# P x V moved behind seven projection matmuls, and VectorE's order of scaling and masking turned round

## The chip, the cores and the metric

One Trainium2 chip, eight NeuronCores. Every core runs the same program on its own 1024 tokens. The metric is the time of one execution in microseconds on the device, taken on the slowest of the eight cores.

## What is computed

One transformer layer with the layer norms behind the residual sums: grouped-query attention with a sliding window of 1024, 32 query heads over 8 key and value heads, then a linear layer with one of four LoRA ranks chosen for each token. Cut to what matters:

```python
q, k, v = rope(x @ wq), rope(x @ wk), x @ wv          # 2 x 4096 tokens, 4096 features
scores  = where(allowed, q k^T * sm_scale, -max)      # allowed: j <= i and j > i - 1024
x = layernorm(x + (softmax(scores) v) @ wo)
r = argmax(softmax(x @ gate_w.T + gate_b))            # which of the ranks 8, 16, 32, 64
x = layernorm(x + x @ W.T + b + x @ A[:rank].T @ B[:, :rank].T)
```

## The kernel before

A core owns 1024 tokens and recomputes keys and values of the 1024 tokens ahead of them (the halo). Each engine runs its own straight program; semaphores, written out by hand, are the only order between engines, and within an engine the order of the source holds. TensorE (PE) does the matmuls, ScalarE the evictions from PSUM and the exp, VectorE rope, masks, scaling and sums, SyncE (SP) issues the transposes by DMA, GpSimd (POOL) the loads, in one queue.

**Start.** Five "quads" of projections (`quad`, line 232), eight jobs of 128 features x 512 tokens each, one PSUM bank for each job. Quads 0 and 1 are keys, 2 and 3 values of the halo, quad 4 the first heads of the core's own tokens. A job is evicted by ScalarE (`evict`, line 421) into one of two raw buffers, and a key or query job is then rotated by VectorE (`rope`, line 499). The eviction of job n waits until the rope of job n-2 is done, and bank b of the next quad until its job is evicted (line 245). VectorE begins with a wait for the three cast tables: cos and sin of the halo, cos and sin of the own tokens, and the edge mask (line 496). They lie in POOL's queue behind all four weight chunks of quad 1 (lines 654 to 659).

**Attention.** 256 units: 16 steps of two heads x 8 tiles of 128 queries, the head changing fastest. Unit u has 128 queries x 1152 keys. For each unit PE issues `scores(u)` (4 matmuls), in odd units from the fifth on `av((u-5)//2)` (P x V of a pair of units, 9 matmuls, one PSUM area beside the scores), and then 12 matmuls of the remaining projections (`filler`; 7 in the last 32 units, and from unit 240 on 7 matmuls of the output projection, `wo_partial`). The order is in lines 327 to 334. Lines that hold it together:

- `scores(u)` waits for exp(u-2), as it writes the same half of PSUM, and in even units for the copy of the last av (lines 293 and 298).
- `mask_max(u)` on VectorE waits for scores(u); it adds the edge mask (L526), then takes the row minimum over the halo part (L529) and the own part (L534). Two units in 16 have no halo part.
- exp(u) on ScalarE (L462) waits for mask_max(u), for the transposed P of unit u-4 and for the reciprocal of u-2; in odd units `d_copy` (L441), the copy of av's result, stands ahead of it. Evictions of finished jobs stand behind it.
- `p_scale(u)` on VectorE waits for exp(u), takes the reciprocal of the row sums (L542) and scales P (L544); SP then issues the transpose of P (L745).
- `av(p)` waits for the two transposes and for exp of the unit ahead (line 314), since its result shares a bank with that unit's scores.

VectorE's order in a unit is mask_max(u), p_scale(u-1), and the rope of a job that was finished in unit u-1 (lines 552 to 558).

**Behind it.** The output projection in 8 blocks of 512 features x 8 token tiles (`wo_mm`), the first layer norm, the transposes of its result z1 by SP (line 749), and the linear layer, again 8 x 8 tiles. In its first block each tile also has 32 small LoRA matmuls (L408). VectorE's `lora(tt)` picks the rank and writes um, SP transposes it to umt (line 753, behind all transposes of z1), and `ffn_close(0, tt)` adds LoRA and bias to the open bank of tile tt with one matmul (L385). It comes behind the matmuls of tile tt+1. Six banks go round; a tile waits until the sum six tiles back is added (`ffn_add`, L623).

Of the kernel before, what the change touches and what calls it, by code (L numbers as in the profile page):

```python
# [44 lines left out]
NST = 48  # L45
LEAD = 32
AVLAG = 5


def slice_of(i):  # L50
# [52 lines left out]
def build_program():  # L103
# [21 lines left out]
    with contextlib.ExitStack() as es:  # L125
# [79 lines left out]
        def sem(name):  # L205
            return E(nc.semaphore(name))

        s_q0 = [sem(f"quad0_in{c}") for c in range(16)]
        s_cst, s_cstf = sem("const_cast_in"), sem("const_f32_in")
        s_w = [[sem(f"w_in{b}_{c}") for c in range(4)] for b in range(2)]  # L210
        s_xo = [sem(f"xown_in{c}") for c in range(4)]
        s_sl = [sem(f"slice_in{c}") for c in range(4)]
# [18 lines left out]
        def tensor_program(t):  # L231
# [24 lines left out]
            def filler(lo, hi):  # L256
                for m in range(lo, hi):
                    f, kc = divmod(m, 32)
                    i, half = divmod(f, 2)
                    n = NQUADJ + f  # L260
                    if kc == 0:
                        t.wait_ge(s_ev, n - 1)
                        if half == 0:
                            t.wait_ge(s_sl[i % 4], 16 * (i // 4 + 1))
                    mm = t.matmul(bank(6 + n % 2), slot_w(i, kc),  # L265
                                  XB[:, kc * 1024 + half * 512:kc * 1024 + half * 512 + 512],
                                  start=(kc == 0), stop=(kc == DC - 1))
                    if kc == DC - 1:
                        mm.then_inc(s_job, 1)

            def wo_partial(lo, hi):
                for m in range(lo, hi):
                    tt, kc = divmod(m, 28)
                    if kc == 0:
                        if tt < 2:
                            t.wait_ge(s_ev, NJOB - 1 + tt)
                        else:
                            t.wait_ge(s_spd, tt - 1)
                    if tt == 0 and kc % 8 == 0:
                        t.wait_ge(s_w[0][kc // 8], 16 * 3)  # L280
                    mm = t.matmul(bank(6 + tt % 2), dview[:, kc, tt * 128:(tt + 1) * 128],
                                  wblk(0, kc, 0, 512), start=(kc == 0), stop=(kc == 27))
                    if kc == 27:
                        mm.then_inc(s_sp, 1)
# [20 lines left out]
            def av(p):  # L305
                s, sg = divmod(p, 8)
                g = s // 2
                if sg == 0:
                    lv = last_job("v", g)
                    t.wait_ge(s_vt[0], 16 * VT_AT[0][lv])  # L310
                    t.wait_ge(s_vt[1], 16 * VT_AT[1][lv])
                t.wait_ge(s_pt[p % 3][0], 16 * (p // 3 + 1))
                t.wait_ge(s_pt[p % 3][1], 16 * (p // 3 + 1))
                t.wait_ge(s_exp, min(2 * p + AVLAG, NU - 1))
                if p > 125:
                    t.wait_ge(s_dcp, p)
                pt = ptv(p)
                for i in range(9):
                    tile = sg + 1 + i if i < 7 else (sg if i == 7 else sg + 8)
                    mm = t.matmul(bank(2, 256, 128), vtile(g, tile), pt[:, i, :],  # L320
                                  start=(i == 0), stop=(i == 8))
                mm.then_inc(s_av, 1)
# [4 lines left out]
            for u in range(NU):  # L327
                scores(u)
                lo, hi = FILL_AT[u], FILL_AT[u + 1]
                if u % 2 == 1 and u >= AVLAG:  # L330
                    av((u - AVLAG) // 2)
                filler(lo, hi)
                if u >= 240:
                    wo_partial((u - 240) * 7, (u - 240) * 7 + 7)

            def wo_mm(ob, tt, bk, k0, k1):
                for kc in range(k0, k1):
# [44 lines left out]
            def ffn_close(ob, tt):  # L382
                if ob == 0:
                    t.wait_ge(s_ut[tt % 2], 16 * (tt // 2 + 1))
                t.matmul(bank((ob * 8 + tt) % 6), umt[:, tt * 128:(tt + 1) * 128],  # L385
                         bb[:, ob * 512:(ob + 1) * 512], start=False, stop=True).then_inc(s_fj, 1)
# [3 lines left out]
            for ob in range(8):  # L390
                for c in range(4):
                    t.wait_ge(s_w[ob % 2][c], 16 * (7 + ob // 2))
                for tt in range(8):
                    m = ob * 8 + tt
                    if m >= 6:
                        t.wait_ge(s_fev, m - 5)
                    if ob == 0:
                        t.wait_ge(s_zt[tt], 16)
                        if tt >= 2:
                            t.wait_ge(s_lv, 4 + 6 * (tt - 1))  # L400
                    for kc in range(DC):
                        zst = dview[:, kc, tt * 128:(tt + 1) * 128]
                        mm = t.matmul(bank(m % 6), zst, wblk(ob % 2, kc, 0, 512),  # L403
                                      start=(kc == 0), stop=False)
                        if tt == 7 and kc in (7, 15, 23):
                            mm.then_inc(s_wf, 1)
                        if ob == 0:
                            lm = t.matmul(bank(6 + tt % 2, CAW), zst,  # L408
                                          R[:, CA0 + kc * CAW:CA0 + (kc + 1) * CAW],
                                          start=(kc == 0), stop=(kc == DC - 1))  # L410
                    if ob == 0:
                        lm.then_inc(s_lo, 1)
                        if tt > 0:
                            ffn_close(0, tt - 1)
                    else:
                        if ob == 1 and tt == 0:
                            ffn_close(0, 7)
                        ffn_close(ob, tt)

        def scalar_program(a):  # L420
# [69 lines left out]
        def vector_program(v):  # L490
# [2 lines left out]
            v.wait_ge(s_lv, 2)  # L493
            v.memset(um[:, 64:65], 1.0).then_inc(s_lv, 1)
            v.memset(um[:, 192:193], 1.0).then_inc(s_lv, 1)
            v.wait_ge(s_cst, 48)
            v.wait_ge(s_cstf, 48)

            def rope(n):
                kind, which, half, own = job_of(n)  # L500
                rp = ROPE_AT[n]
                if own:
                    co = R[:, COSO + half * 512:COSO + half * 512 + 512]
                    si = R[:, SINO + half * 512:SINO + half * 512 + 512]
                else:
                    co = KV[:, half * 512:half * 512 + 512]
                    si = KV[:, 1024 + half * 512:1024 + half * 512 + 512]
                dst = ktile(which, own * 1024 + half * 512, 512) if kind == "k" else qrot(which, half * 512, 512)
                v.wait_ge(s_ev, n + 1)
                v.wait_ge(s_rope, rp - 1) if rp > 1 else None  # L510
                v.tensor_mul(R[:, SCA:SCA + 512], raw(n), co).then_inc(s_rm, 1)  # L511
                v.tensor_mul(R[:, SCB:SCB + 512], sw(n), si).then_inc(s_rm, 1)
                v.wait_ge(s_rm, 2 * rp)
                if kind == "q" and which >= 4:
                    v.wait_ge(s_sc, 16 * (which // 2 - 1))
                v.tensor_add(dst, R[:, SCA:SCA + 512], R[:, SCB:SCB + 512]).then_inc(s_rope, 1)
# [32 lines left out]
            for n in jobs_done_in(-1):  # L549
                if KINDS[n] != "v":  # L550
                    rope(n)
            for u in range(NU):
                mask_max(u)
                if u >= 1:
                    p_scale(u - 1)
                    for n in jobs_done_in(u - 1):
                        if KINDS[n] != "v":
                            rope(n)
# [67 lines left out]

            for tt in range(8):
                lora(tt)
                if tt >= 1:
                    ffn_add(tt - 1)  # L630
            for o in range(7, 64):
                ffn_add(o)
                if o >= 56:
                    tt = o - 56
                    v.wait_ge(s_fst, o + 1)
                    ln_head(8 + tt, tt)
                    if tt >= 2:
                        v.wait_ge(s_y[tt % 2], 32 * (tt // 2))
                    v.tensor_scalar(stg(tt, 2048, 2048), zt(tt, 2048, 2048), rstd[:, tt:tt + 1],
                                    nbias[:, tt:tt + 1], ALU.mult, ALU.add).then_inc(s_ov, 1)  # L640

        def gpsimd_program(g_):
# [8 lines left out]
                g_.dma_start(out=R[:, a:a + SLOT], in_=src[:, c * SLOT:(c + 1) * SLOT],  # L651
                             max_dma_last_dim=8192).then_inc(s_w[blk][c], 16)

            for c in range(4):
                chunk_load(1, c, wquad[1])
            for dst, src in ((KV[:, 0:2048], cs_h), (R[:, COSO:COSO + 2048], cs_o),
                             (c_edge[:, :], edge_l)):
                g_.dma_start(out=dst, in_=src, max_dma_last_dim=8192).then_inc(
                    s_cst, 16)

            def quad_chunk_used(q, c):
                if c < 3:
# [213 lines left out]
```

## Time and profile before

| what | us |
|---|---|
| runs shown | 2383.41, 2383.47, 2412.37; median 2383.47 |
| the profiled execution, as timed | 2388.82 |
| its span (core 7, the slowest) | 2387.3 |
| spans of the eight cores | 2353.3 to 2387.3 |
| PE busy | 2097.9 (88% of the span) |
| VectorE busy | 993.3 (42%) |
| ScalarE busy | 587.1 (25%) |

A row of a timeline gives start, duration, engine, line and operation, shapes, count, and in brackets the idle time before it with what ended it. DVE is VectorE, ACT is ScalarE. Matmul ends are modelled, so the starts of matmuls are the safer measure. A share over the whole span is an average over stages with different limits: the start (to about 375 us), attention (to about 1456), the output projection (to about 1892) and the linear layer.

### The profile page before, as it was taken

The numbers are of one execution on the slowest core, as the hardware profiler recorded it, in microseconds if no ns is written. First come the engines' busy times: TensorE is split into PE (matmuls) and PEld (weight loads), VectorE is DVE, ScalarE is ACT, GpSimd is POOL, SyncE is SP. The second block draws the span as 40 slices with busy tenths as digits, with TensorE's granted clock in tenths as the row PEclk, the third lists the DMA queues.
The fourth block names the chain that finished last, engine by engine and source line by source line (L and its number), as shares of the span: only waits on it lengthen the run. The fifth ranks groups of instructions, "written<-read, shape, count | busy, mean of one in ns | idle before, by whom it ended". The sixth has DMA issues, their size and how long they took to land.

```text
span 2387.3 us, 30994 instructions; the slowest of 8 cores (2353.3 to 2387.3 us)
## 1 busy us (share of the span) xinstructions
PE 2097.9 (88%) x10688; PEld 1016.1 (43%) x10688; DVE 993.3 (42%) x2408; ACT 587.1 (25%) x990; POOL 117.7 (5%) x177
## 2 busy tenths in 40 slices
PE   6499888888888888888888768899999979999998
PEld 2144333444444444444444434344444444444443
DVE  0020005666677666767667664221222422111124
ACT  0130014444444544544444432000000000000003
POOL 3000000000000000000000000000000000000000
PEclk9899989999999999999999989899999989999999
DMA  9973955776777867887767675955554923344426
GB/s 152 170 113 60 152 96 91 111 117 111 127 117 118 126 108 124 123 121 116 124 108 126 110 120 93 155 88 96 100 106 85 190 45 72 72 79 80 80 44 282
DMA packets 407449, 269.28 MB, mean 113 GB/s; under 512 B 358272, under 2 KB 366592, under 8 KB 405248
## 3 DMA queue, kind: packets, MB, share of 16 engines
q0 software_dynamic: 49744, 162.11, 39.9%
q1 hardware_dynamic: 357552, 105.20, 25.2%
q8 instruction: 88, 1.44, 0.2%
q14 instruction: 65, 0.53, 0.1%
HBM read 324.24 MB, written 16.78 MB: 143 GB/s over the span
## 4 chain that ended last, share of the span: by engine, by line
PE 63%; DMA 9%; issue 7%; DVE 7%; ACT 5%; another core or an unknown queue 5%; SPq 1%; DVEq 1%; ACTq 0%; POOL 0%; POOLq 0%
PE PS L403 18%; PE PS L338 16%; PE PS L265 12%; PE PS L248 8%; DMA R<-R 6%; PE PS L320 6%; ACT R L462 5%; DVE PS L529 3%; DVE PS L526 2%; DMA KV<-R 2%; SPq L749 1%; DVE PS L534 1%; DMA R<-wo_r 1%; PE PS L299 1%
## 5 line engine op out<-in xcount | busy, mean ns | idle before, releaser
L265 PE MATMUL PS<-XB,R 128*128 128x512 bf16 x2816 | 654.6, 382 | 3.1 <-ACT R L436 3.1
L403 PE MATMUL PS<-R,KV 128*128 128x512 bf16 x2048 | 462.0, 380 | 1.6 <-DVE XB L592 1.6
L338 PE MATMUL PS<-R,KV 128*128 128x512 bf16 x1840 | 400.0, 381 | 11.9 <-DMA R<-wo_r 11.9
L462 ACT ACTIVATE R<-PS,nmax 128x1152 bf16<-128x1152 f32 x256 | 312.1, 1219 | 389.4 <-DVE rcp L542 382.6
L265 PEld LDWEIGHTS PS<-XB,R 128*128 128x128 bf16 x2816 | 272.7, 99 | 287.7 <-issue 12.3
L248 PE MATMUL PS<-XB,R 128*128 128x512 bf16 x1280 | 288.6, 387 | 73.4 <-DMA R<-wquad 29.4
L403 PEld LDWEIGHTS PS<-R,KV 128*128 128x128 bf16 x2048 | 200.8, 98 | 244.3 <-issue 4.4
L320 PE MATMUL PS<-R,KV 128*128 128x256 bf16 x1152 | 152.1, 279 | 169.7 <-ACT R L462 133.6
L338 PEld LDWEIGHTS PS<-R,KV 128*128 128x128 bf16 x1840 | 180.6, 98 | 231.1 <-issue 15.7
L248 PEld LDWEIGHTS PS<-XB,R 128*128 128x128 bf16 x1280 | 125.8, 99 | 235.7 <-issue 94.0
L534 DVE TENSOR_SCALAR_CACHE_REDUCE PS<-PS,nmid 128x256 f32<-128x256 f32 (+6 forms) x224 | 200.0, 893 | 43.5 <-DVE PS L529 43.5
L526 DVE TENSOR_TENSOR PS<-PS,c_edge 128x256 f32<-128x256 f32 x256 | 110.2, 430 | 248.8 <-PE PS L302 238.7
L320 PEld LDWEIGHTS PS<-R,KV 128*128 128x128 bf16 x1152 | 105.8, 99 | 201.1 <-issue 187.9
L592 DVE TENSOR_TENSOR XB<-PS,XB 128x512 bf16<-128x512 f32 x60 | 41.5, 691 | 314.3 <-PE PS L338 294.3
L623 DVE TENSOR_TENSOR XB<-PS,XB 128x512 bf16<-128x512 f32 x64 | 44.2, 691 | 306.4 <-PE PS L385 306.2
L529 DVE TENSOR_SCALAR_CACHE_REDUCE PS<-PS,c_halo 128x896 f32<-128x896 f32 (+6 forms) x224 | 168.0, 750 | 0.0
L544 DVE TENSOR_SCALAR R<-R,rcp 128x1152 bf16<-128x1152 bf16 x256 | 135.2, 528 | 30.4 <-DVE rcp L542 1.4
L477 ACT ACTIVATE rstd<-rstd 128x1 f32<-128x1 f32 x16 | 3.2, 203 | 510.0 <-DVE rstd L570 510.0
L511 DVE TENSOR_TENSOR R<-R 128x512 bf16<-128x512 bf16 x80 | 33.5, 419 | 190.8 <-ACT R L436 190.8
L299 PE MATMUL PS<-KV,R 128*128 128x512 bf16 x256 | 97.8, 382 | 1.9 <-ACT R L462 1.3
L441 ACT ACTIVATE KV<-PS 128x256 bf16<-128x256 f32 x128 | 49.1, 383 | 183.0 <-PE PS L320 182.5
L477 ACT ACT_TABLE_LOAD x1 | 1.3, 1283 | 374.2 <-DVE rstd L570 374.2
(72 smaller groups left out, 1238.4 us busy)
## 6 DMA issues: line engine op xcount, KB each, us to landing
R<-wsl POOLq DMA_DIRECT2D x44, 1024.0 KB, 9.6
R<-wo_r POOLq DMA_DIRECT2D x32, 1024.0 KB, 16.5
R<-w_r POOLq DMA_DIRECT2D x32, 1024.0 KB, 14.2
R<-wquad POOLq DMA_DIRECT2D x16, 1024.0 KB, 40.0
y<-R SPq DMA_DIRECT2D x16, 1024.0 KB, 5.3
XB<-xt POOLq DMA_DIRECT2D x16, 512.0 KB, 35.9
XB<-xt POOLq DMA_DIRECT2D x4, 2048.0 KB, 25.2
XB<-xo POOLq DMA_DIRECT2D x8, 1024.0 KB, 25.8
```

The lines of the kernel that those rows point to most:

```text
L248: mm = t.matmul(bank(b), wblk(blk, kc, sl * 128, 128), XB[:, kc * 1024 + half * 512:kc * 1024 + half * 512 + 512], start=(kc == 0), stop=( ...
L265: mm = t.matmul(bank(6 + n % 2), slot_w(i, kc), XB[:, kc * 1024 + half * 512:kc * 1024 + half * 512 + 512], start=(kc == 0), stop=(kc == D ...
L299: t.matmul(PS[:, b0:b0 + 512], q, ktile(g, (sg + 1) * 128, 512), start=True, stop=True)
L320: mm = t.matmul(bank(2, 256, 128), vtile(g, tile), pt[:, i, :], start=(i == 0), stop=(i == 8))
L338: mm = t.matmul(bank(bk), dview[:, kc, tt * 128:(tt + 1) * 128], wblk(ob % 2, kc, 0, 512), start=(kc == k0), stop=(kc == k1 - 1))
L403: mm = t.matmul(bank(m % 6), zst, wblk(ob % 2, kc, 0, 512), start=(kc == 0), stop=False)
L441: a.activation(dview[:, 2 * s:2 * s + 2, sg * 128:(sg + 1) * 128], bank(2, 256, 128).rearrange("p (h q) -> p h q", q=128), AF.Copy).then_i ...
L462: a.activation(pbuf(u), PS[:, sbuf0(u):sbuf0(u) + KW], AF.Exp, bias=nmax[:, u % 2:u % 2 + 1], scale=-1.0, accum_out=sums[:, u % 2:u % 2 + ...
L526: v.tensor_add(edge, edge, c_edge[:, :]).then_inc(s_m0, 1)
L529: v.tensor_scalar(halo, halo, c_halo[:, :], HUGE, ALU.add, ALU.min, accum_out=nmid[:, u % 2:u % 2 + 1]).then_inc(s_m1, 1)
L534: v.tensor_scalar(own, own, 0.0, nmid[:, u % 2:u % 2 + 1] if sg < 7 else HUGE, ALU.add, ALU.min, accum_out=nmax[:, u % 2:u % 2 + 1]).then_ ...
L544: v.tensor_scalar_mul(pbuf(u), pbuf(u), rcp[:, u % 2:u % 2 + 1]).then_inc(s_pn, 1)
```

## The change

Four edits, all in the order of work; no operation is added or taken away.

- In odd units PE issues seven of the projection matmuls (`AVMID`) ahead of av and the rest behind it; from unit 240 on, five of the `wo_partial` matmuls ahead of it and two behind.
- VectorE does p_scale(u-1) ahead of mask_max(u).
- The halo table moves up in POOL's queue, behind the first chunk of quad 1, and VectorE waits for it alone; the own tables and the edge mask have a semaphore of their own, on which the ropes of own tokens wait.
- In the first block of the linear layer a closing comes three tiles behind its tile (`CLOSELAG`) instead of one, and so does its sum.

```diff
+AVMID = 7
+CLOSELAG = 3
...
                 if u % 2 == 1 and u >= AVLAG:
+                    mid = min(hi, lo + AVMID)
+                    filler(lo, mid)
+                    if u >= 240:
+                        wo_partial((u - 240) * 7, (u - 240) * 7 + 5)
                     av((u - AVLAG) // 2)
-                filler(lo, hi)
-                if u >= 240:
-                    wo_partial((u - 240) * 7, (u - 240) * 7 + 7)
+                    filler(mid, hi)
+                    if u >= 240:
+                        wo_partial((u - 240) * 7 + 5, (u - 240) * 7 + 7)
+                else:
+                    filler(lo, hi)
+                    if u >= 240:
+                        wo_partial((u - 240) * 7, (u - 240) * 7 + 7)
...
-                        if tt > 0:
-                            ffn_close(0, tt - 1)
+                        if tt >= CLOSELAG:
+                            ffn_close(0, tt - CLOSELAG)
                     else:
                         if ob == 1 and tt == 0:
-                            ffn_close(0, 7)
+                            for t0 in range(8 - CLOSELAG, 8):
+                                ffn_close(0, t0)
                         ffn_close(ob, tt)
...
-            v.wait_ge(s_cst, 48)
+            v.wait_ge(s_cst, 16)
...
+                if own:
+                    v.wait_ge(s_csto, 32)
                 v.wait_ge(s_ev, n + 1)
...
             for u in range(NU):
+                if u >= 1:
+                    p_scale(u - 1)
                 mask_max(u)
                 if u >= 1:
-                    p_scale(u - 1)
                     for n in jobs_done_in(u - 1):
...
-                if tt >= 1:
-                    ffn_add(tt - 1)
-            for o in range(7, 64):
+                if tt >= CLOSELAG:
+                    ffn_add(tt - CLOSELAG)
+            for o in range(8 - CLOSELAG, 64):
                 ffn_add(o)
...
-            for c in range(4):
+            chunk_load(1, 0, wquad[1])
+            g_.dma_start(out=KV[:, 0:2048], in_=cs_h, max_dma_last_dim=8192).then_inc(s_cst, 16)
+            for c in range(1, 4):
                 chunk_load(1, c, wquad[1])
-            for dst, src in ((KV[:, 0:2048], cs_h), (R[:, COSO:COSO + 2048], cs_o),
-                             (c_edge[:, :], edge_l)):
-                g_.dma_start(out=dst, in_=src, max_dma_last_dim=8192).then_inc(
-                    s_cst, 16)
+            g_.dma_start(out=R[:, COSO:COSO + 2048], in_=cs_o, max_dma_last_dim=8192).then_inc(s_csto, 16)
+            g_.dma_start(out=c_edge[:, :], in_=edge_l, max_dma_last_dim=8192).then_inc(s_csto, 16)
```

## Rows read from the trace of the kernel before

**Rows 1.** Windows: stretch, length, busy us by engine, PE's granted clock, DMA share, GB/s.

```profile
700.00:900.00 200.00, 173.38 (x966) 91.16 (x964) 138.12 (x365) 96.51 (x166) 6.31 (x9) 0.99 0.73 118
1405.00:1457.00 52.00, 37.44 (x218) 20.45 (x217) 35.80 (x94) 21.63 (x37) 0.00 (x0) 0.97 0.46 88
```

**Rows 2.** Waits: engine, line, releaser, us in total, times, longest us.

```profile
PE PS L320 <- ACT R L462: 133.6, 114, 2.9
...
PE PS L320 <- DMA R<-R: 36.1, 12, 8.1
...
PE PS L385 <- DMA umt<-um: 16.3, 2, 13.5
...
DVE rcp L542 <- ACT R L462: 1.5, 1, 1.5
```

**Rows 3.** Timeline of PE: a pair of units, and the opening of the output projection.

```profile
1044.24 1.14 PE L320 MATMUL PS<-R,KV 128*128 128x256 bf16 x9 [1.05 <-ACT R L462]
1045.22 2.75 PE L265 MATMUL PS<-XB,R 128*128 128x512 bf16 x12
...
1052.28 1.14 PE L320 MATMUL PS<-R,KV 128*128 128x256 bf16 x9 [0.73 <-ACT R L462]
...
1456.96 6.21 PE L346 MATMUL PS<-R,KV 128*128 128x512 bf16 x28
```

**Rows 4.** Timeline of ScalarE: first exp, a copy of av, an exp near the end, the last.

```profile
377.86 1.22 ACT L462 ACTIVATE R<-PS,nmax 128x1152 bf16<-128x1152 f32 x1 [3.76 <-DVE PS L534]
...
1045.48 0.38 ACT L441 ACTIVATE KV<-PS 128x256 bf16<-128x256 f32 x1 [1.38 <-PE PS L320]
...
1446.06 1.22 ACT L462 ACTIVATE R<-PS,nmax 128x1152 bf16<-128x1152 f32 x1 [2.47 <-DVE rcp L542]
...
1455.99 1.21 ACT L462 ACTIVATE R<-PS,nmax 128x1152 bf16<-128x1152 f32 x1
```

**Rows 5.** Timeline of VectorE in the last units of attention.

```profile
1445.71 0.14 DVE L534 DVE_READ_ACCUMULATOR PS<-PS,nmid 128x1 f32 x1
1445.71 0.16 DVE L542 RECIPROCAL rcp<-sums 128x1 f32<-128x1 f32 x1
...
1446.42 0.43 DVE L526 TENSOR_TENSOR PS<-PS,c_edge 128x256 f32<-128x256 f32 x1
...
1448.56 0.14 DVE L534 DVE_READ_ACCUMULATOR PS<-PS,nmid 128x1 f32 x1
...
1453.38 0.42 DVE L526 TENSOR_TENSOR PS<-PS,c_edge 128x256 f32<-128x256 f32 x1
...
1455.20 0.14 DVE L534 DVE_READ_ACCUMULATOR PS<-PS 128x1 f32 x1
...
1457.46 0.16 DVE L542 RECIPROCAL rcp<-sums 128x1 f32<-128x1 f32 x1 [1.47 <-ACT R L462]
```

**Rows 6.** The start: timelines of PE and VectorE, and DMA issues (KB, us to landing).

```profile
88.75 3.61 PE L248 MATMUL PS<-XB,R 128*128 128x512 bf16 x16 [1.88 <-DMA R<-wquad]
117.99 12.37 PE L248 MATMUL PS<-XB,R 128*128 128x512 bf16 x49 [25.63 <-ACT R L436]
...
114.66 0.42 DVE L511 TENSOR_TENSOR R<-R,KV 128x512 bf16<-128x512 bf16 x1 [112.94 <-DMA c_edge<-edge_l]
...
115.52 0.43 DVE L516 TENSOR_TENSOR KV<-R 128x512 bf16<-128x512 bf16 x1
...
R<-wquad POOLq DMA_DIRECT2D x16, 1024.0 KB, 40.0
...
KV<-cs_h POOLq DMA_DIRECT2D x1, 512.0 KB, 88.6
```

**Rows 7.** Timeline of VectorE: the first operation of lora for tiles 1, 2 and 3.

```profile
1909.18 0.16 DVE L606 TENSOR_TENSOR g<-PS,c_gb 128x4 f32<-128x4 f32 x1 [6.47 <-PE PS L408]
...
1933.14 0.16 DVE L606 TENSOR_TENSOR g<-PS,c_gb 128x4 f32<-128x4 f32 x1 [8.43 <-PE PS L408]
...
1941.25 0.16 DVE L606 TENSOR_TENSOR g<-PS,c_gb 128x4 f32<-128x4 f32 x1 [5.22 <-PE PS L408]
```

More of the change, by code:

```diff
@@ L208, in build_program @@
         s_q0 = [sem(f"quad0_in{c}") for c in range(16)]
-        s_cst, s_cstf = sem("const_cast_in"), sem("const_f32_in")
+        s_cst, s_csto, s_cstf = sem("halo_tables_in"), sem("own_tables_in"), sem("const_f32_in")
         s_w = [[sem(f"w_in{b}_{c}") for c in range(4)] for b in range(2)]
```

## The prediction

> **What bounds the kernel now.** I read the spans of the cores first, then the windows by stage, then the waits of TensorE (PE), and last the timelines of one pair of attention units, of the end of attention, of the start and of the LoRA tiles. Core 7 is the slowest of the eight, and the rows are of it. In the middle of attention PE is busy 173 of 200 us at a granted clock of 0.99, VectorE 138 and ScalarE 97 [rows 1]: PE is nearest to its limit, and the question is what ends its idle time. The largest wait is that of line 320, P x V, on the exp of line 462: 133.6 us in 114 waits [rows 2]. The pair of units in [rows 3] shows it: 1.05 us idle before one av, 0.73 before the next, and 8.04 us from av to av, so about 7.3 us of PE work in a pair. The exp of the first unit starts at 377.86 and that of the last (the 256th) at 1455.99 [rows 4]: 1078.1 us for 255 steps, 4.23 us each. That is the stage in which the change acts most.
>
> The second thing to see is what VectorE and ScalarE do at the same time. Now mask_max(u) runs while exp(u-1) runs, and p_scale(u-1) comes after it, when its exp is long done: the reciprocal of line 542 waits for an exp once in 256 times, for 1.5 us [rows 2]. The two engines work side by side.
>
> **The order on VectorE.** The change puts p_scale(u-1) ahead of mask_max(u). p_scale(u-1) begins with a wait for exp(u-1) (line 539), and mask_max(u) now stands behind it on the same engine, although its scores may be ready. exp(u) waits for mask_max(u) (line 456). So there is a ring, one turn for each unit: exp(u-1), reciprocal and scale, mask(u), exp(u). No amount of PE work ahead shortens it. Its price from start to start:
> - exp to reciprocal: 1.47 us, from 1455.99 to 1457.46, the one place where the reciprocal now waits for its exp [rows 4, 5].
> - reciprocal to the first instruction of the next mask, back to back: 1445.71 to 1446.42, 0.71 us [rows 5].
> - that mask to the end of its last accumulator read: 1446.42 to 1448.70, 2.28 us. For the two units in 16 that have no halo part: 1453.38 to 1455.34, 1.96 us [rows 5].
> - from there to the exp: 1445.85 to 1446.06, 0.21 us [rows 4, 5].
>
> A turn is 4.67 us, or 4.35 for the 32 units without halo. From the first exp to the last: 223 x 4.67 + 32 x 4.35 = 1180.6 us. Against 1078.1 that is **+102.5 us**.
>
> What could sit in the ring besides? rope comes after mask(u) and before p_scale(u). The three operations take from 114.66 to 115.95, 1.29 us [rows 6]; the time from the end of the mask to the next reciprocal is 0.21 + 1.47 = 1.68 us, so rope hides under the exp, with 0.4 us to spare, if its eviction is done. The eviction of a job of unit u-1 goes on ScalarE right after exp(u-1) and takes about 2 us (3.3 us from the first rope to PE's restart at the start, less the rope's 1.3 [rows 6]), and the ring leaves ScalarE about 3.3 us free; its matmuls end earlier, as PE is ahead. d_copy starts 1.24 us after its av does, as 1045.48 stands to 1044.24 [rows 3, 4]; av starts when exp(u-1) is done, and the copy is finished over 1 us before exp(u) is due, even behind an eviction. I cost all three at nothing; without that cover a rope is worth up to 1.3 us each.
>
> **The move of av.** Line 320 still waits for exp(u-1). In the ring of two turns (9.3 us) PE has 7.3 us of work, so 7 projection matmuls before the wait or none before it changes nothing in the loop: PE is to wait about 2 us in each pair, for the same exp. The 133.6 us are not gained; they come back as a longer wait in the same place. The transposes of P that are late now (36.1 us in 12 waits [rows 2]) are worth nothing more either: P is scaled earlier and three longer turns pass before its av, so I expect most of these waits gone, inside the ring's time and not on top of it. The last av of the loop is followed by 2 matmuls instead of 7, and its exp is that of unit 254: the opening of the output projection then starts 1.47 + 0.98 for the av (1044.24 to 1045.22) + 0.43 for two matmuls (12 take 2.6) = 2.88 us after exp(254), and exp(255) starts 4.35 us after it. So it comes 1.5 us before exp(255), where now, at 1456.96, it comes 1.0 us behind it [rows 3, 4]. **-2.4 us**, as long as the last transposes of P come in time, as they do now.
>
> **The tables.** At the start PE stops after the first two banks of quad 1, from 92.36 to 117.99, because VectorE's first rope waits for all three tables until 114.66 [rows 6]. These lie behind four chunks in POOL's queue. Chunk 0 was there at 88.75 at the latest [rows 6]. Between then and 114.66 the queue moved three chunks of 1024 KB, two tables of 512 KB and the edge mask of 64 KB, so 25.9 us for 4160 KB. The halo table alone behind chunk 0 takes 512/4160 of that, 3.2 us: it lands at about 92, and the first rope starts there, some 22.7 us earlier. The eviction and PE follow 3.3 us behind that, as now (114.66 to 117.99 [rows 6]). Chunks 1 to 3 come 3.2 us later, up to 111, but chunk 1 is needed only when chunk 0 has run on all eight banks, at about 106. The later loads are released by PE's progress and move with it. After a stop of 25.6 us the first matmuls ran slowly: 49 took 12.37 us, where the pace of the 16 before the stop (3.61 us) gives 11.1 [rows 6]; I count 1.3 us of this as saved too. **-24 us**; the bounds are -18 (the table as late as a whole chunk more) and -26.
>
> **The closings.** In the LoRA tiles PE waits 13.5 us for the transposed um of tile 0 [rows 2], which stands behind the transposes of z1 on SP's queue. In the trace lora of tile 2 starts 23.96 us after that of tile 1, and the next 8.11 us later [rows 7]: the wait and a slow restart cost 15.9 us. With CLOSELAG 3 that closing comes behind tile 3, two tiles or 16 us later, and the 13.5 us are covered with 2 us to spare. The other, shorter wait on line 385 (2.8 us of the 16.3) comes for the last tile, whose place does not change. **-16 us**; bounds -10 and -18. The banks go free later, but the first that is used again (tile 6) needs tile 0's sum, which is added behind tile 3.
>
> **Sum.** 2387.3 of span, or 2388.8 as this execution was timed; 2388.8 + 102.5 - 2.4 - 24 - 16 = **2449 us**. The runs have a median of 2383.5, 5 us below this execution. Core 7 has more waits on late transposes here than I expect of any core once the ring sets the pace, so I take the sum itself, not 5 us less.
>
> **A rule of the Trainium skill.** The page "TensorE: Matmul & The Clock Gate", section "Architectural detail: the array is 16× 32×32, not 1× 128×128", says that ScalarE and VectorE take their instructions strictly in order, and that only TensorE's weight loads are pulled ahead. By that rule the ring exists and the sum stands; no row here shows a ready mask held behind a waiting reciprocal, because the order of before does not produce it. If the mask could pass, the result would be the second rival, 2219 us.
>
> **Rivals.**
> 1. The ring is longer: evictions come late and ropes stand in it. There are 73 ropes in the loop; at 1.3 us each, +95 us: 2544 us. Half of them, 2496. For it: the spare 0.4 us is small. Against it: the free 3.3 us on ScalarE.
> 2. The other side, faster: VectorE does the mask of u while p_scale(u-1) waits, or its scale is so early that the ring does not close. Then the gain of the move is real: 112 pairs at 7.3 us and 16 shorter ones at about 6, with 36 us of late transposes, are 950 us; 2388.8 - 128 - 42 = 2219 us. It decides from a turn of 4.39 us downward, where the change is no loss (1078.1 + 42.4 us over 255), and a turn of 4.2 us or less makes it faster by 2%. Against it: even with the two hand-overs between the engines at nothing (0.2 us each by the one of mask to exp) a turn is still near 4.3 us.
> 3. The ring is there but cheaper: a turn of 4.3 us gives 255 x 4.26 = 1086, +8 - 42: 2355 us, and 4.5 us gives 2406. Less than 2% either way. Against it: each of the four pieces was read at a place where nothing else was waited for.
> 4. PE's clock falls to 1.2 GHz, as it waits 2 us in every pair. A pair would be some 14.6 us: about 3060 us. Against it: in the last stretch, where PE is busy only 37 of 52 us, the granted clock is 0.97 [rows 1]. The same page of the Trainium skill, section "HAM oscillation — how this bites in real kernels", warns of clocks lost to pauses between groups of matmuls; the 0.97 speaks against that here.
>
> **Numbers.** Forecast, a ring of 4.6 to 4.75 us with the two savings within their bounds: 0.82, from 2425 to 2485. Rival 1 beyond that: 0.08. Rival 3: 0.06. Rival 2: 0.03. Rival 4: 0.01. Less than 2% (47.7 us) is about what cannot be told from no change here; slower by over 2% begins at 2431. Of the forecast's share 0.04 lies below that. Slower: 0.78 + 0.08 + 0.01 = 0.87; same: 0.04 + 0.06 = 0.10; faster: 0.03.
>
> **What would show it.** Right: exp to exp 4.6 to 4.75 us in all of attention, the same on all cores; ScalarE's exp released by line 534, the reciprocal by exp with about 1.5 us idle before it in nearly every unit; PE's wait at line 320 longer, some 2 us in each pair, with the transposes gone from the list; the first rope near 92 us; no 13.5 us wait at line 385. Wrong: exp to exp near 4.0 with PE without gaps, or ropes between mask and reciprocal with the exp long done.

## The result and the profile after

The changed kernel is slower. Its profiled execution took 2466.0 us, the next undisturbed one 2479.5; the ratio to the kernel before is 1.0343, with a 95% interval of 1.0205 to 1.0481. Here and below the times are of executions in which no die was held at a lower clock from start to end, as the comparisons use them too; the medians of all executions are higher for some kernels.

The slowest core is core 0 now (span 2464.5 us), and the cores lie closer together than before, 2448.3 to 2464.5. The waits of core 0, in the columns of [rows 2]:

```profile
ACT R L473 <- DVE PS L547: 515.7, 254, 3.9
...
DVE rcp L555 <- ACT R L473: 352.2, 255, 6.2
...
PE PS L322 <- ACT R L473: 224.6, 123, 3.2
...
PE PS L322 <- DMA R<-R: 6.9, 1, 6.9
...
DVE um L630 <- DMA umt<-um: 5.2, 1, 5.2
...
PE PS L395 <- DMA umt<-um: 2.7, 1, 2.7
```

The reciprocal waited for its exp once in 256 times before; now it does so 255 times. The exp (line 473 now) waits for the mask 254 times. PE's wait at av for the exp has not gone: 224.6 us, where it was 133.6 [rows 2]. The late transposes fell from 36.1 to 6.9 us.

The ring is seen best in the timelines of VectorE and of ScalarE, two turns in the middle of attention. VectorE:

```profile
1046.43 0.16 DVE L555 RECIPROCAL rcp<-sums 128x1 f32<-128x1 f32 x1 [1.68 <-ACT R L473]
1046.70 0.52 DVE L557 TENSOR_SCALAR R<-R,rcp 128x1152 bf16<-128x1152 bf16 x1
1047.13 0.42 DVE L539 TENSOR_TENSOR PS<-PS,c_edge 128x256 f32<-128x256 f32 x1
...
1049.28 0.14 DVE L547 DVE_READ_ACCUMULATOR PS<-PS,nmid 128x1 f32 x1
1051.10 0.16 DVE L555 RECIPROCAL rcp<-sums 128x1 f32<-128x1 f32 x1 [1.68 <-ACT R L473]
...
1053.95 0.42 DVE L524 TENSOR_TENSOR R<-R 128x512 bf16<-128x512 bf16 x1
...
1054.88 0.43 DVE L529 TENSOR_TENSOR R<-R 128x512 bf16<-128x512 bf16 x1 [0.17 <-DVE R L525]
1055.78 0.16 DVE L555 RECIPROCAL rcp<-sums 128x1 f32<-128x1 f32 x1 [0.47 <-ACT R L473]
```

ScalarE:

```profile
1040.28 1.22 ACT L473 ACTIVATE R<-PS,nmax 128x1152 bf16<-128x1152 f32 x1 [1.26 <-DVE PS L547]
...
1044.95 1.22 ACT L473 ACTIVATE R<-PS,nmax 128x1152 bf16<-128x1152 f32 x1 [3.36 <-DVE PS L547]
...
1047.64 0.38 ACT L452 ACTIVATE KV<-PS 128x256 bf16<-128x256 f32 x1 [1.39 <-PE PS L322]
1049.62 1.22 ACT L473 ACTIVATE R<-PS,nmax 128x1152 bf16<-128x1152 f32 x1 [1.59 <-DVE PS L547]
```

From exp to exp it is 4.67 us twice (1040.28, 1044.95, 1049.62). Exp to reciprocal takes 1.48, reciprocal to mask 0.70, mask to its last read 2.29, that to the exp 0.20. In the third unit a rope stands between mask and reciprocal, and the reciprocal still comes 4.68 us after the one before: the rope fills some 1.2 us of the 1.7 in which VectorE would have waited. PE fills less of its time in the same stretch as [rows 1]:

```profile
700.00:900.00 200.00, 164.12 (x867) 83.87 (x885) 129.29 (x331) 89.27 (x153) 5.61 (x8) 0.96 0.64 108
```

164 us in place of 173, and the granted clock is 0.96 in place of 0.99: PE's clock stood at the lower of its two levels, 1.2 GHz, in five short stretches of these 200 us, each right at a wait of about 2 us ahead of an av (before: in one). The start and the LoRA tiles, VectorE's timeline, as in [rows 6] and [rows 7]:

```profile
93.22 0.42 DVE L524 TENSOR_TENSOR R<-R,KV 128x512 bf16<-128x512 bf16 x1 [91.50 <-DMA KV<-cs_h]
...
2000.36 0.16 DVE L620 TENSOR_TENSOR g<-PS,c_gb 128x4 f32<-128x4 f32 x1 [6.46 <-PE PS L418]
...
2008.26 0.16 DVE L620 TENSOR_TENSOR g<-PS,c_gb 128x4 f32<-128x4 f32 x1 [6.48 <-PE PS L418]
...
2016.15 0.16 DVE L620 TENSOR_TENSOR g<-PS,c_gb 128x4 f32<-128x4 f32 x1 [1.33 <-PE PS L418]
```

The first rope starts 21.4 us earlier (core 0 here, core 7 before), and tiles 1, 2 and 3 follow one another in 7.9 us.

All kernels by stage, slowest core of the profiled execution (us; the last column is worked out as the span less the last exp):

| kernel | execution | first exp | last exp | attention | behind it |
|---|---|---|---|---|---|
| before (core 7) | 2388.8 | 377.9 | 1456.0 | 1078.1 | 931.3 |
| changed (core 0) | 2466.0 | 354.3 | 1548.4 | 1194.1 | 916.1 |
| e1, order undone | 2220.2 | 351.7 | 1302.2 | 950.4 | 916.4 |
| e2, order alone | 2525.4 | 377.5 | 1589.0 | 1211.5 | 934.9 |
| e3, av alone | 2259.4 | 380.7 | 1326.9 | 946.2 | 931.0 |
| e4, scale two back | 2226.5 | 352.9 | 1309.1 | 956.3 | 915.8 |
| e5, ring longer | 2528.4 | 373.4 | 1612.5 | 1239.1 | 914.4 |
| e6, tables alone | 2365.7 | 357.0 | 1432.1 | 1075.2 | 932.0 |
| e7, closings alone | 2366.1 | 376.9 | 1447.9 | 1071.0 | 916.7 |
| e8, undone and longer | 2224.3 | 354.2 | 1307.5 | 953.3 | 915.3 |
| e9, 5 matmuls | 2260.8 | 361.8 | 1342.8 | 980.9 | 916.4 |
| e10, 12 matmuls | 2280.2 | 357.8 | 1362.7 | 1004.9 | 916.0 |

The cores of one execution differ too: attention took 1057.2 to 1078.1 us on the eight cores of the kernel before, 1191.0 to 1195.5 in the changed kernel. Differences of a few us between two rows say little.

### The profile page after: what moved, and what is told of

Same layout as the page of the kernel before. It is cut to its first block, busy times and chain, and to the rows that moved or that the text cites. A ratio compares the mean times of both kernels' runs of the same rounds, so it can differ in the third digit from the quotient of the medians.

```text
span 2464.5 us, 30864 instructions; the slowest of 8 cores (2448.3 to 2464.5 us)
## 1 busy us (share of the span) xinstructions
PE 2125.1 (86%) x10478; PEld 1015.2 (41%) x10688; DVE 1009.4 (41%) x2408; ACT 589.2 (24%) x990; POOL 118.1 (5%) x177
## 4 chain that ended last, share of the span: by engine, by line
PE 43%; DVE 22%; issue 14%; ACT 11%; DMA 4%; another core or an unknown queue 4%; DVEq 1%; ACTq 1%; POOL 0%; SPq 0%; POOLq 0%
PE PS L413 18%; PE PS L348 16%; ACT R L473 10%; DVE PS L547 8%; PE PS L250 8%; DVE PS L542 7%; DVE PS L539 4%; DVE rcp L555 2%; DMA KV<-R 2%; DMA R<-wo_r 1%; DMA R<-R 1%; DVE R L557 1%; PE PS L395 1%; PE PS L356 1%
## 5 line engine op out<-in xcount | busy, mean ns | idle before, releaser
L267 PE MATMUL PS<-XB,R 128*128 128x512 bf16 x2724 | 675.4, 389 | 7.3 <-ACT R L447 1.8
L322 PE MATMUL PS<-R,KV 128*128 128x256 bf16 x1152 | 163.5, 292 | 231.6 <-ACT R L473 224.6
L250 PE MATMUL PS<-XB,R 128*128 128x512 bf16 x1255 | 289.0, 390 | 50.7 <-DMA R<-wquad 26.2
L555 DVE RECIPROCAL rcp<-sums 128x1 f32<-128x1 f32 x256 | 42.0, 164 | 352.3 <-ACT R L473 352.2
L557 DVE TENSOR_SCALAR R<-R,rcp 128x1152 bf16<-128x1152 bf16 x256 | 133.6, 522 | 28.1 <-DVE rcp L555 1.2
```

Source lines behind the costliest of these rows:

```text
L250: mm = t.matmul(bank(b), wblk(blk, kc, sl * 128, 128), XB[:, kc * 1024 + half * 512:kc * 1024 + half * 512 + 512], start=(kc == 0), stop=( ...
L267: mm = t.matmul(bank(6 + n % 2), slot_w(i, kc), XB[:, kc * 1024 + half * 512:kc * 1024 + half * 512 + 512], start=(kc == 0), stop=(kc == D ...
L555: v.reciprocal(rcp[:, u % 2:u % 2 + 1], sums[:, u % 2:u % 2 + 1]).then_inc(s_rcp, 1)
L557: v.tensor_scalar_mul(pbuf(u), pbuf(u), rcp[:, u % 2:u % 2 + 1]).then_inc(s_pn, 1)
```

## The experiments

**e1: the order undone, the rest kept.**

```diff
             for u in range(NU):
-                if u >= 1:
-                    p_scale(u - 1)
                 mask_max(u)
                 if u >= 1:
+                    p_scale(u - 1)
                     for n in jobs_done_in(u - 1):
```

> The changed kernel with VectorE's old order (mask of u, then scale of u-1); av behind 7 matmuls, tables and closings stay as changed. Theory, the ring exp - scale - mask - exp is what costs and nothing else does: exp to exp falls from 4.67 us to PE's pace, about 7.3 us for a pair of units, 5.8 to 6.3 in the last 16 pairs. Attention from first to last exp 920 to 955 us, in place of 1194; 2190 to 2225 us in all. Rival, av behind the matmuls brings a new wait of its own (the copy of av or the scores that wait for it): attention stays near 1078 us and the whole is 2345 or more.

2220.2 us; the ratio to the kernel before on the same chip is 0.9321 (0.9282 to 0.9361). Attention is 950.4 us. This version beats both kernels: without two lines the change is a gain of 6.8%. Its windows and its waits:

```profile
700.00:900.00 200.00, 195.17 (x1114) 103.66 (x1113) 160.08 (x419) 110.58 (x191) 7.01 (x10) 1.00 0.86 138
```

```profile
PE PS L322 <- DMA R<-R: 38.4, 20, 13.9
...
ACT R L473 <- DMA R<-R: 29.5, 8, 10.1
...
PE PS L322 <- ACT R L473: 18.1, 18, 2.6
...
DVE rcp L555 <- ACT R L473: 8.9, 3, 6.2
```

PE is busy 195 of 200 us. Its wait for the exp went from 224.6 to 18.1 us, and what is left at av are mostly late transposes of P.

**e2: the order alone, on the kernel before.** The diff is that of e1 the other way round, with av, tables and closings as before.

> The kernel before with VectorE's new order alone. Theory of the ring: every turn 4.67 us (4.36 without halo), attention 1185 to 1195 us whatever place av has, the whole 2384 + 112 = about 2496 us; PE waits at av's line about 2 us in each pair. Rival, the loss needs the moved av (its copy comes late and holds the exp): within 20 us of 2384.

2525.4 us in one execution, against 2384 to 2387 of the kernel before on the same chip (without an interval) and 29 above the 2496 expected. The loss needs nothing but the order. It is even larger than with the rest of the change: attention is 1211.5 us, 17 more than in the changed kernel, and my range for it ended at 1195. Its waits:

```profile
ACT R L462 <- DVE PS L534: 527.4, 254, 4.7
...
PE PS L320 <- ACT R L462: 245.6, 124, 4.0
...
DVE PS L526 <- PE PS L302: 14.1, 25, 1.2
```

25 masks waited 14.1 us for their scores, which in the changed kernel none did. PE's timeline and a window show what came ahead of such a mask (unit 42, which waited 0.59 us):

```profile
567.76 1.38 PE L320 MATMUL PS<-R,KV 128*128 128x256 bf16 x9 [2.05 <-ACT R L462]
568.93 4.25 PE L265 MATMUL PS<-XB,R 128*128 128x512 bf16 x12
```

```profile
568.50:571.90 3.40, 3.40 (x11) 1.31 (x10) 2.08 (x6) 1.31 (x2) 0.00 (x0) 0.50 1.01 158
```

Behind its wait at av PE ran at a granted clock of 0.50, the level of 1.2 GHz, and the 12 matmuls took 4.25 us in place of the 2.75 of [rows 3]. All 25 waits come right behind such a stretch. In e2 all 12 matmuls lie between av and the next scores, in the changed kernel only five. So in e2 the scores come late, and the mask that waits for them stands in the ring, which would account for 14.1 of the 17 us. So moving av saved some us even there, which I had put at nothing.

**e3: av alone, on the kernel before** (the PE part of the change).

> The kernel before with av behind 7 matmuls alone. Theory: with the old order on VectorE the exp of u-1 ends 1.1 us behind the scores of u and the 7 matmuls take 1.5 us, so the wait of 133.6 us goes: attention 920 to 955 us, the whole 2225 to 2262 us. Rival, the wait only moves (scores wait for the copy of av, or exp for it): 2360 or more.

2259.4 us; ratio 0.9479 (0.9437 to 0.9520). Attention 946.2 us, close to e1. PE's wait for the exp is 21.4 us, where it was 133.6 [rows 2]:

```profile
PE PS L321 <- ACT R L471: 21.4, 18, 2.6
```

The move of av does what it is for once VectorE keeps its order.

**e4: the scale two units back.**

```diff
             for u in range(NU):
-                if u >= 1:
-                    p_scale(u - 1)
+                if u >= 2:
+                    p_scale(u - 2)
                 mask_max(u)
...
+            p_scale(NU - 2)
             p_scale(NU - 1)
```

> The changed kernel, but VectorE scales P of unit u-2, not u-1, ahead of the mask of u. Theory: what costs is the wait for the exp just ahead; the ring is then two units long, 4.67 us for two, and binds nobody: VectorE's reciprocal hardly waits, attention 920 to 960 us, the whole 2190 to 2230 us. Rival, scaling ahead of masking costs in itself (the mask comes 0.7 us later in each unit): exp to exp at least 4.4, 2400 us or more.

2226.5 us, attention 956.3; a second execution took 2244.8, 15 above the range. The scale stands ahead of the mask here as in the changed kernel, yet the loss is gone: the reciprocal waits for an exp twice, 6.1 us in all.

```profile
DVE rcp L555 <- ACT R L473: 6.1, 2, 4.7
```

So it is not scaling first that costs, it is waiting for the exp of the unit just ahead.

**e5 and e8: a known time put into the ring**, in the changed kernel (e5) and in e1 (e8).

```diff
                 v.tensor_scalar_mul(pbuf(u), pbuf(u), rcp[:, u % 2:u % 2 + 1]).then_inc(s_pn, 1)
+                v.memset(stats[:, (u % 2) * 192:(u % 2) * 192 + 192], 0.0)
```

> The changed kernel with a memset of 128 x 192 f32 on VectorE behind each scale, in the ring. Its output is as before. Theory: each turn grows by the start-to-start time of that memset, some 0.15 to 0.3 us, and the whole by 255 times as much, 40 to 75 us over the changed kernel. Rival, a ring that is not what sets the pace (PE or the transposes do): under 10 us.

> The same memset behind each scale, in the kernel with the old order on VectorE and all other parts of the change. Theory: VectorE has room there, so within 15 us of that kernel. If VectorE were the bound in any order, 40 to 75 us more.

VectorE's timeline of e5:

```profile
1039.51 0.16 DVE L555 RECIPROCAL rcp<-sums 128x1 f32<-128x1 f32 x1 [1.69 <-ACT R L473]
1039.78 0.52 DVE L557 TENSOR_SCALAR R<-R,rcp 128x1152 bf16<-128x1152 bf16 x1
1040.29 0.22 DVE L558 MEMSET stats<- 128x192 f32 x1
1040.42 0.41 DVE L539 TENSOR_TENSOR PS<-PS,c_edge 128x256 f32<-128x256 f32 x1
```

Reciprocal to mask is 0.91 us, 0.2 more. Exp to exp is 4.86 in most turns (1038.03 to 1042.89 and on to 1047.75), and attention is 45.0 us longer than in the changed kernel; 255 x 0.19 is 48. Behind e1's order the same memset makes 2.8 us in attention (953.3 against 950.4), no more than cores differ, as VectorE has room there. The whole of e5, one execution, is 62 us above the changed kernel; 19 of these come ahead of the first exp, where the edit does nothing, and I leave them out. On core 0 they do not arise: its first exp comes at 353.4 in e5 and 354.3 in the changed kernel, and its span is 2507.0 against 2464.5, 42.5 us longer.

**e6 and e7: tables alone, closings alone**, each on the kernel before, as in the diff of the change.

> The kernel before with the early halo table alone. Theory: the first rope starts at 92 in place of 114.7 us, and all behind it moves by 23 to 25 us: about 2359 us. Rival, the weight chunks behind the table come too late or the shift is lost before attention: 2375 or more.

> The kernel before with closings and sums three tiles behind alone. Theory: the wait of 13.5 us for the first transposed um goes, with the slow restart 16 us: about 2368 us. Rival, another wait of the same tiles takes its place (z1's transposes, the rank of tile 2, a bank): 2378 or more.

e6: 2365.7 us in the profiled execution, 2359.8 to 2363.3 in four more, ratio 0.9896 (0.9871 to 0.9922), so 20 to 25 us, clear of nothing but under 2%; the first rope starts at 92.45 us. e7: 2366.1 and 2365.9, against a median of 2385.6 of the kernel before on that chip: about 19 us, without an interval. Both as expected in all. But in e7 only 14.6 us of it lie behind the last exp (916.7 for 931.3), where the edit acts; the other 7 lie in attention, where it does nothing.

**e9 and e10: the place of av, in e1.** AVMID is 5 and 12 in place of 7.

> As the kernel with VectorE's old order and the rest of the change, but av behind 5 matmuls in place of 7. Theory, the place of av is right as soon as the matmuls ahead of it cover the rest of the exp (1.2 us from the scores' end to av now): 5 take 1.08 us, so PE waits some 0.15 us in each pair: 2220 to 2240 us. Rival, an earlier av pays, because its copy comes earlier and the exp behind the copy with it: under 2210.

> As above, but av behind all 12 matmuls of its unit (in the last units still 5). Theory: the scores of the next unit then stand right behind av and wait for its copy on ScalarE (line 298), 0.7 us of PE in each pair, 112 times: 2285 to 2310 us. Rival, only the exp matters to av: 2220 us as with 7.

e10: 2280.2 and 2284.0 us, 5 and 1 below the range. Scores wait for the copy of av 80.4 us in 124 waits, 0.65 us each:

```profile
PE PS L301 <- ACT KV L452: 60.2, 100, 1.0
...
PE PS L302 <- ACT KV L452: 20.2, 24, 0.8
```

e9 is a miss: 2260.8 us, ratio 0.9426 (0.9378 to 0.9474), where I expected at most 2240. These two ran on another chip, where the kernel before took some 10 us more; the ratios, which leave the chip out, still stand apart from e1's. PE's wait for the exp is only 24.3 us there, 6 more than in e1. What grew are late transposes: 50.6 us on PE and 47.7 on ScalarE, against 38.4 and 29.5 in e1:

```profile
PE PS L322 <- DMA R<-R: 50.6, 24, 11.7
...
ACT R L473 <- DMA R<-R: 47.7, 11, 8.7
```

An av that comes earlier leaves its transposes less time; that would fit, and e10, on the chip of e9 and with av later, waited for them only 15.0 us on PE and 9.7 on ScalarE. But e1 was not run on that chip. Of the 40 us between e9 and e1, 10 lie ahead of the first exp, where the place of av does nothing; how much of the 30 in attention comes from it stays open.

## Why the prediction was right, and where it was off

The forecast was 2449 us and slower; measured was 2466, in the range. On core 7, where before and after can be set side by side, the span grew by 75.2 us where 60.1 were forecast: 24.5 less ahead of the first exp, 116.0 more in attention, 16.2 less behind it. By its own steps:

**The order on VectorE: the mechanism and the turn were right, the sum of the turns was 13.5 us short.** The four pieces came out within 0.02 us of those added up, and 4.67 and 4.36 us are the turns of 218 of the 255. e1, e2 and e4 show that the order is needed and enough for the loss, e5 that the ring sets the pace. By the rule that VectorE takes its instructions strictly in order (the Trainium skill, "TensorE: Matmul & The Clock Gate", section "Architectural detail: the array is 16× 32×32, not 1× 128×128") the mask had to stand behind the waiting reciprocal; the 255 waits of line 555 agree.

But attention took 1194.1 us, not 1180.6. The failed step is "most of these waits gone, inside the ring's time and not on top of it", and with it the cost of nothing for all that might stand in the ring. One wait for a late transpose was left, and it did come on top. The timelines of the changed kernel, PE and then ScalarE:

```profile
1480.81 2.08 PE L322 MATMUL PS<-R,KV 128*128 128x256 bf16 x9 [6.88 <-DMA R<-R]
```

```profile
1474.03 1.22 ACT L473 ACTIVATE R<-PS,nmax 128x1152 bf16<-128x1152 f32 x1 [3.60 <-DMA R<-R]
...
1482.99 0.38 ACT L452 ACTIVATE KV<-PS 128x256 bf16<-128x256 f32 x1 [7.65 <-PE PS L322]
1483.27 1.21 ACT L473 ACTIVATE R<-PS,nmax 128x1152 bf16<-128x1152 f32 x1
```

av of unit 241 waited 6.88 us for a transpose, its copy stands ahead of exp(241) on ScalarE, and the turn took 9.24 us: with the turn ahead of it, 4.8 us lost. Of the other 8.7 us, 7.9 lie in 32 turns that are 0.1 to 0.6 us longer. VectorE's timeline shows one of them and a plain one:

```profile
511.65 0.62 DVE L547 TENSOR_SCALAR_CACHE_REDUCE PS<-PS,nmid 128x384 f32<-128x384 f32 x1 [0.54 <-DVE PS L542]
...
516.33 0.63 DVE L547 TENSOR_SCALAR_CACHE_REDUCE PS<-PS,nmid 128x384 f32<-128x384 f32 x1 [0.19 <-DVE PS L542]
```

The pause between two instructions of the same engine is 0.54 us in place of 0.19. These turns lie at the same 32 units on all eight cores (two cores have one more), so they go with the place in the program. Nine of the 32 pauses are ScalarE's, ahead of the exp. In e5, where each unit has one instruction more on VectorE and ScalarE's program is as before, these nine stand at the same units (36, 52, 69, 118, 135, 151, 184, 217 and 235), while of VectorE's 23 only three do. So each engine's pauses go with the place in its own program; what holds them is not shown by any run here.

**Rope, eviction and copy of av at nothing: right.** The unit with a rope, above, has the same turn. **The move of av: half right.** The wait came back at the same line, larger. That the move changes nothing in the loop was off: e2 against the changed kernel puts it at up to 17 us.

**The tables: right.** -24 us were forecast; on core 7 the first exp moved from 377.86 to 353.38, 24.5 us.

**The opening of the output projection: right on core 7, given back on core 0.** On core 7 it came 1.50 us ahead of the last exp, as forecast, and the linear layer began 2.7 us earlier behind that exp (434.4 for 437.1). On core 0 it came 1.2 us ahead, but the granted clock was 0.81 from 1547 to 1555 us, and its first 27 matmuls took 7.62 us, where 28 took 6.21 before [rows 3] and on core 7. Core 0, then core 7:

```profile
1547.20 7.62 PE L356 MATMUL PS<-R,KV 128*128 128x512 bf16 x27
```

```profile
1545.95 6.21 PE L356 MATMUL PS<-R,KV 128*128 128x512 bf16 x28
```

**The closings: the wait right, the saving mis-sized.** -16 us were forecast. Tile 2's lora follows tile 1's by 7.9 us in place of 23.96, 16 us; the rank of tile 2 waited 5.2 us for umt (line 630), and no tile of PE waited for it. But on core 7 the linear layer as a whole went from 494.2 to 480.7 us, 13.5 less. The prediction kept the wait at the last tile as it was; it went from 2.83 to 3.13 us, and the tile behind it now came out of it at the lower clock (0.64 from 2058 to 2061 us). That tile on core 7, changed kernel and then before:

```profile
2056.67 0.97 PE L395 MATMUL PS<-KV,umt 128*128 128x512 bf16 x2 [3.13 <-DMA umt<-um]
2057.44 8.42 PE L413 MATMUL PS<-R,KV 128*128 128x512 bf16 x32
```

```profile
1983.89 7.07 PE L403 MATMUL PS<-R,KV 128*128 128x512 bf16 x32
```

**The rivals.** The longer ring by exposed ropes did not come. The faster rival, with a mask that passes the waiting scale, did not come in the changed kernel; its 2219 us are close to what e1 gives with the order undone. A clock at 1.2 GHz throughout did not come either (with the pairs of rival 2, 112 at 14.6 and 16 at 12 us, its sum would be some 3095 us, not 3060): the granted clock fell from 0.99 to 0.96 in the stretch of [rows 1], in short stretches behind PE's waits, and the turns in it are the same. Where more work stood behind those waits, in e2, it would account for some 14 us. The Trainium skill ("TensorE: Matmul & The Clock Gate", section "HAM oscillation — how this bites in real kernels") warns of clock lost to pauses between groups of matmuls. The trace agrees in direction; the loss here is those 0.03.

## What to carry to other kernels

Ahead of a reordering on an engine, draw the ring: if instruction A of unit u-1 waits for another engine's result of u-1, and B behind it feeds that engine's work on u, then the two engines no longer overlap, and the turn is the sum of both with two hand-overs, however much work others have queued. The sum could be read beforehand here, from the few places where the old trace has the same pieces back to back. Where early work is wanted all the same, let it be that of two units back (e4); and judge edits of one change apart from each other, as here three gains of some 125, 20 to 25 and 14 to 19 us were hidden under one loss.

## What the runs showed that I had not expected

Late transposes of P, which the longer ring hides, are the largest wait left at av once it is gone: 38.4 us on PE and 29.5 on ScalarE in e1, whose PE is busy 195 of 200 us. And av behind all 12 matmuls costs some 50 us (e10 against e1, with 10 us taken off for the chip), as its copy is then waited for at once. Of the three places tried, 5, 7 and 12 matmuls, 7 is the best; the copy of av sets the late side, and what sets the early side stays open (e9).
